# A third layer 0 slot for the first image pair, layer 0 evacuations on ScalarE, halves swapped by chunk, and the first pair's layer 1 chain moved into the second pair

## The edit

Layer 0 of pair 0 uses three slots in turn; the third is two of the three layer 1 banks, which now are one tensor. ScalarE takes some layer 0 evacuations: groups 5, 7, 9, 11 and 13 of pair 0, and groups 3, 5, 7 and 9 of pairs 1 and 2. In pair 0 VectorE takes 24 statistics of pair 1 (12 before) among the groups, and 4 behind them. Pair 0's x1 chain runs among the first groups of pair 1, as it did for later pairs, and the two duos between the pairs move into pair 1, which now has five. A duo is now groups of equal side in two neighbouring chunks, and the halves of the output are swapped in odd chunks (and the last group) rather than in odd groups, so most chunks are stored whole, by one DMA or two. In pairs 1 to 3 an even group with no duo behind it has its moved product finished at once.

```diff
 CHUNKS = PLANE // CHUNK
 PAIR_BUFS = 3
 L0_SLOTS, L1_BANKS = 2, 3
+FIRST_SLOTS = L0_SLOTS + 1
 LOW, HIGH = slice(0, C), slice(C, P)
-DUOS_AFTER = [(0,) * 7, (0, 1, 0, 1, 0, 1, 0), (1,) * 7, (1,) * 7]
-DUOS_BETWEEN = 2
-STATS_AFTER = [(0, 0, 0, 0, 2, 2, 0, 0, 2, 2, 0, 0, 2, 2), (2, 2, 2, 3, 3, 3, 3, 3, 3, 4, 0, 0, 0, 0),
-               (2, 2, 2, 3, 3, 3, 3, 3, 3, 4, 0, 0, 0, 0), (0,) * 14]
-STATS_BETWEEN = (4, 4)
+DUOS_AFTER = [(0,) * 7, (0, 0, 1, 1, 1, 1, 1), (1,) * 7, (1,) * 7]
+STATS_AFTER = [(0, 0, 0, 4, 0, 4, 0, 4, 0, 4, 0, 4, 0, 4), (2, 2, 2, 3, 3, 3, 3, 3, 3, 4, 0, 0, 0, 0),
+               (1, 1, 2, 2, 3, 3, 4, 4, 4, 4, 0, 0, 0, 0), (0,) * 14]
+GROUPS_BY_SCALAR = [(5, 7, 9, 11, 13), (3, 5, 7, 9), (3, 5, 7, 9), ()]
 GATHER_AFTER = 4
...
         w1_diagonals = pairs[PAIR_BUFS - 1][:, 0:TAPS * C].rearrange("p (j c) -> p j c", j=TAPS)
         slots = [ctx.enter_context(nc.psum_tensor(f"slot{s}", [P, GROUP_PIECES, BANK], f32)) for s in range(L0_SLOTS)]
-        l1_banks = [ctx.enter_context(nc.psum_tensor(f"l1_bank{b}", [P, BANK], f32)) for b in range(L1_BANKS)]
+        l1_ps = ctx.enter_context(nc.psum_tensor("l1_ps", [P, L1_BANKS, BANK], f32))
         small_ps = ctx.enter_context(nc.psum_tensor("small_ps", [P, BANK], f32))
         params_loaded, offsets_loaded = sem("params_loaded"), sem("offsets_loaded")
...
         bias_in = column(BIAS)
-        STORE = 3 * 16
+        def swapped(g):
+            return g // CHUNK_GROUPS % 2 == 1 or g == GROUPS - 1
+        def stores_of(j):
+            return sum(1 + swapped(g) for g in {2 * j + (j == CHUNKS - 1), 2 * j})
         def pair(n):
             return pairs[n % PAIR_BUFS]
...
         def shifted_pieces(g):
             return pieces_of(shifted[g // CHUNK_GROUPS], g % CHUNK_GROUPS)
+        def slot_number(t):
+            return t % FIRST_SLOTS if t < GROUPS else t % L0_SLOTS
         def slot_of(t):
-            return slots[t % L0_SLOTS][:, :, 0:PIECE]
-        chains = [("x", 0), ("x1", 0), ("x", 1)]
-        for n in range(2, PAIRS):
+            if slot_number(t) == L0_SLOTS:
+                return l1_ps[:, 0:GROUP_PIECES, 0:PIECE]
+            return slots[slot_number(t)][:, :, 0:PIECE]
+        def by_scalar(t):
+            return t % GROUPS in GROUPS_BY_SCALAR[t // GROUPS]
+        def wait_l0_out(engine, t):
+            scalars = sum(by_scalar(u) for u in range(t + 1))
+            engine.wait_ge(l0_added, t + 1 - scalars)
+            if scalars:
+                engine.wait_ge(l0_evacuated, scalars)
+        chains = [("x", 0)]
+        for n in range(1, PAIRS):
             chains += [("x", n), ("x1", n - 1)]
         chains.append(("x1", PAIRS - 1))
...
         TOTAL = PAIRS * GROUPS
-        duo_after, first = {}, DUOS_BETWEEN
+        duo_after, first = {}, 0
         for n in range(1, PAIRS):
             for i in range(CHUNKS):
                 if DUOS_AFTER[n][i]:
                     duo_after[n, 2 * i] = first
                     first += 1
-        between, leftover, last = range(DUOS_BETWEEN), range(first, TOTAL // 2 - CHUNKS), range(TOTAL // 2 - CHUNKS,
-                                                                                                TOTAL // 2)
+        leftover, last = range(first, TOTAL // 2 - CHUNKS), range(TOTAL // 2 - CHUNKS, TOTAL // 2)
+        def duo_groups(d):
+            n, i = divmod(d, CHUNKS)
+            first_group = n * GROUPS + (4 * (i // 2) + i % 2 if i < CHUNKS - 1 else GROUPS - 2)
+            return first_group, first_group + (2 if i < CHUNKS - 1 else 1)
         piece_order = []
         for d in range(TOTAL // 2):
             steps = ((0, 0), (0, 1), (1, 0), (1, 1)) if d in duo_after.values() else ((0, 0), (1, 0), (0, 1), (1, 1))
-            piece_order += [(2 * d + side, k) for side, k in steps]
+            piece_order += [(duo_groups(d)[side], k) for side, k in steps]
         place = {piece: q for q, piece in enumerate(piece_order)}
         def taken_by_vector(t):
-            return t >= TOTAL - GROUPS and t % 2 == 1
+            return t >= TOTAL - GROUPS and swapped(t % GROUPS)
         def evacuations(q):
-            by_vector = sum(taken_by_vector(t) for t, k in piece_order[:q])
-            return q - by_vector, by_vector
+            vectors = sum(taken_by_vector(t) for t, k in piece_order[:q])
+            return q - vectors, vectors
         def bank_of(t, k):
-            return l1_banks[place[t, k] % L1_BANKS][:, 0:PIECE]
+            return l1_ps[:, place[t, k] % L1_BANKS, 0:PIECE]
         def piece_of(n, g, k):
             return pieces_of(pair(n), g)[:, k, :]
...
         def _(sp):
             def load(n, j):
                 if n >= PAIR_BUFS:
-                    sp.wait_ge(stored[n % PAIR_BUFS][j], STORE * pair_uses(n - PAIR_BUFS))
+                    sp.wait_ge(stored[n % PAIR_BUFS][j], 16 * stores_of(j) * pair_uses(n - PAIR_BUFS))
                 elif n == PAIR_BUFS - 1 and j == 0:
                     sp.wait_ge(w1_placed, 1)
                 sp.dma_start(pair(n)[:, chunk_span(j)], x_pairs[n, :, chunk_span(j)]) \
                     .then_inc(x_loaded[n % PAIR_BUFS][j], 16)
+            def store_groups(n, first, end, done):
+                span = slice(first * GROUP, end * GROUP)
+                if not swapped(first):
+                    sp.dma_start(out_pairs[n, :, span], pair(n)[:, span]).then_inc(done, 16)
+                else:
+                    sp.dma_start(out_pairs[n, LOW, span], pair(n)[HIGH, span]).then_inc(done, 16)
+                    sp.dma_start(out_pairs[n, HIGH, span], pair(n)[LOW, span]).then_inc(done, 16)
             def store(n, j):
-                by_scalar, by_vector = evacuations(2 * GROUP_PIECES * (n * CHUNKS + j + 1))
-                sp.wait_ge(l1_evacuated, by_scalar)
-                if by_vector:
-                    sp.wait_ge(l1_added, by_vector)
-                plain, swapped = (slice(g * GROUP, (g + 1) * GROUP) for g in (2 * j, 2 * j + 1))
+                scalars, vectors = evacuations(1 + max(place[n * GROUPS + g, GROUP_PIECES - 1]
+                                                       for g in (2 * j, 2 * j + 1)))
+                sp.wait_ge(l1_evacuated, scalars)
+                if vectors:
+                    sp.wait_ge(l1_added, vectors)
                 done = stored[n % PAIR_BUFS][j]
-                sp.dma_start(out_pairs[n, :, plain], pair(n)[:, plain]).then_inc(done, 16)
-                sp.dma_start(out_pairs[n, LOW, swapped], pair(n)[HIGH, swapped]).then_inc(done, 16)
-                sp.dma_start(out_pairs[n, HIGH, swapped], pair(n)[LOW, swapped]).then_inc(done, 16)
+                if swapped(2 * j) == swapped(2 * j + 1):
+                    store_groups(n, 2 * j, 2 * j + 2, done)
+                else:
+                    for g in (2 * j, 2 * j + 1):
+                        store_groups(n, g, g + 1, done)
             for rows in (LOW, HIGH):
                 sp.dma_start(params[rows, :], channel_parameters).then_inc(params_loaded, 16)
...
                 if g == 0 and k == 0:
                     act.wait_ge(bias_ready, x1_chain(n) + 1)
                 act.wait_ge(l1_filled, place[t, k] + 1)
+                side = int(swapped(g))
                 nc.scalar.activation(piece_of(n, g, k), bank_of(t, k), ACT.Identity,
-                                     bias=bias1[:, n % 2, t % 2:t % 2 + 1]).then_inc(l1_evacuated, 1)
+                                     bias=bias1[:, n % 2, side:side + 1]).then_inc(l1_evacuated, 1)
+            def layer0(t):
+                n, g = divmod(t, GROUPS)
+                act.wait_ge(bias_ready, x_chain(n) + 1)
+                act.wait_ge(l0_filled, t + 1)
+                nc.scalar.activation(pieces_of(pair(n), g), slot_of(t), ACT.Identity, bias=bias0[:, n % 2, :],
+                                     accum_out=x1_sums[:, n % 2, 0, g:g + 1]).then_inc(l0_evacuated, 1)
             def duo(d):
                 for t, k in piece_order[4 * d:4 * d + 4]:
...
             x_root(0)
             for n in range(PAIRS):
                 for g in range(GROUPS):
+                    if n == 0 and by_scalar(g):
+                        layer0(g)
                     if g > 0:
                         square(n, g - 1)
-                    elif n > 1:
+                    elif n > 0:
                         square(n - 1, GROUPS - 1)
-                    if g == 2 and n > 1:
+                    if g == 2 and n > 0:
                         x1_root(n - 1)
                     if g == 11 and 0 < n < PAIRS - 1:
                         x_root(n + 1)
...
                     at, side = g - g % 2, g % 2
                     if (n, at) in duo_after:
                         for k in range(GROUP_PIECES):
-                            layer1(2 * duo_after[n, at] + side, k)
+                            layer1(duo_groups(duo_after[n, at])[side], k)
+                    if n > 0 and by_scalar(n * GROUPS + g):
+                        layer0(n * GROUPS + g)
                 if n == 0:
```

(68 more changed lines are left out.)

## What the kernel has to compute

```python
# x: (64, 64, 112, 112) float32
def _gn(v, G=32, eps=1e-5):
    g = v.reshape(B_, G, C_ // G, H_, W_)
    m = jnp.mean(g, axis=(2, 3, 4), keepdims=True)
    s = jnp.var(g, axis=(2, 3, 4), keepdims=True)
    return ((g - m) / jnp.sqrt(s + eps)).reshape(v.shape)

def _L0_conv_ref(x, weight, bias, offsets):
    ...
    sampled = x_padded[:, c_idx[:, None, None], h_idx[:, :, None], w_idx[:, None, :]]
    return jnp.einsum('bchw,co->bohw', sampled, weight) + bias[None, :, None, None]

def _L1_conv_ref(x, weights):
    ...
    return jnp.einsum('oc,bchw->bohw', w_full, x)

x = x + _L0_conv_ref(_gn(x), L0_conv_weight, L0_conv_bias, L0_conv_offsets)
x = x + _L1_conv_ref(_gn(x), L1_conv_weights)
```

## Baseline

| what | before |
|---|---|
| time, median of 3 runs (lowest to highest) | 264.33 us (260.67 to 268.36) |
| profiled execution: its time, span of the slowest core | 264.15 us, 262.4 us |
| spans of the 8 cores | 258.2 to 262.4 us |
| TensorE matmul, VectorE, ScalarE busy | 179.4 (68%), 168.1 (64%), 120.2 us (46%) |
| layer 0 evacuation on VectorE, 128x896, x56 | mean 1147 ns |
| square on ScalarE, 128x896, x56 | mean 1041 ns, and 187 ns to read its sum |
| layer 1 evacuation on ScalarE, 128x448, x98 | mean 623 ns |
| statistics on VectorE, 128x448, x112 | mean 614 ns |
| moved by DMA | 69.15 MB, mean 264 GB/s |
| load of a pair's chunk, 896 KB, issue to landing | median 15.4 us |

### Profiler output for the unedited kernel

One profiled execution on the slowest core, in us unless ns is written; L12 is line 12 of the kernel. 1 busy time (PEld: TensorE's weight loads), 2 busy tenths in 40 slices (PEclk: granted clock), 3 DMA queues, 4 the chain that ended last, 5 costly groups with the idle time before them and its releaser, 6 DMA issues.

```text
span 262.4 us, 4026 instructions; the slowest of 8 cores (258.2 to 262.4 us)
## 1 busy us (share of the span) xinstructions
PE 179.4 (68%) x1508; PEld 76.0 (29%) x1508; DVE 168.1 (64%) x415; ACT 120.2 (46%) x221; POOL 41.5 (16%) x48
## 2 busy tenths in 40 slices
PE   0030176665571559869687999987999999969950
PEld 0020032222220224323223444322646433323310
DVE  2978733374849870889997699887647553434540
ACT  1020003333333150456535766665677888775520
POOL 9914600004311000111111100250110000000000
PEclk9999999999999575999999999999799999999995
DMA  6999989999999974089796989999997765479997
GB/s 103 282 316 320 276 284 278 280 322 336 315 341 338 304 296 168 26 230 239 239 256 199 261 253 287 243 310 316 339 316 292 266 215 157 142 234 289 312 309 257
DMA packets 16915, 69.15 MB, mean 264 GB/s; under 512 B 3608, under 2 KB 3736, under 8 KB 16896
## 3 DMA queue, kind: packets, MB, share of 16 engines
q1 hardware_dynamic: 12704, 51.63, 62.5%
q0 software_dynamic: 4032, 17.27, 21.8%
q10 hardware_dynamic: 160, 0.00, 0.0%
HBM read 51.63 MB, written 25.69 MB: 295 GB/s over the span
## 4 chain that ended last, share of the span: by engine, by line
PE 52%; DVE 21%; DMA 16%; issue 3%; ACT 2%; SPq 2%
PE slot L642 20%; PE l_bank L622 15%; DMA pairs<-in_x 13%; PE slot L605 11%; DVE pairs L512 11%; DVE bn L414 5%; DMA out<-pairs 3%; PE slot L606 1%; SPq L242 1%; ACT square_out L310 1%; DVE moments L418 1%; PE l_bank L623 1%; ACT pairs L319 1%; PE slot L643 1%; PE small_ps L687 1%
## 5 line engine op out<-in xcount | busy, mean ns | idle before, releaser
L642 PE MATMUL slot<-pairs,w_plain 64*64 64x448 f32 x224 | 100.7, 575 | 25.1 <-DVE pairs L512 23.6
L643 PE MATMUL slot<-pairs,w_plain 64*64 64x448 f32 x224 | 100.8, 575 | 0.0
L512 DVE TENSOR_SCALAR_CACHE_REDUCE pairs<-slot,minus_bias 128x896 f32<-128x896 f32 x56 | 64.2, 1147 | 55.6 <-PE slot L606 54.6
L606 PE MATMUL slot<-shifted,w_swapped 64*64 64x448 f32 x224 | 98.1, 562 | 0.0
L605 PE MATMUL slot<-shifted,w_swapped 64*64 64x448 f32 x224 | 97.5, 560 | 0.0
L310 ACT ACTIVATE square_out<-pairs,shift_guess 128x896 f32<-128x896 f32 x56 | 58.3, 1041 | 84.9 <-DVE pairs L512 81.0
L622 PE MATMUL l_bank<-pairs,w_scaled 64*64 64x448 f32 x224 | 89.7, 576 | 2.6 <-ACT pairs L319 2.1
L623 PE MATMUL l_bank<-pairs,w_scaled 64*64 64x448 f32 x224 | 89.7, 578 | 0.0
L414 DVE BATCH_NORM_STATS2 bn<-pairs 128x6 f32<-128x448 f32 x112 | 62.6, 614 | 5.7 <-DMA pairs<-in_x 5.6
L319 ACT ACTIVATE pairs<-l_bank,bias 128x448 f32<-128x448 f32 x98 | 56.9, 623 | 13.6 <-PE l_bank L623 13.1
L298 POOL DMA_INDIRECT shifted<-in_x,index x28 | 27.8, 994 | 150.5 <-PE slot L606 133.6
(11 more groups left out here) (76 smaller groups left out, 66.0 us busy)
## 6 DMA issues: line engine op xcount, KB each, us to landing
pairs<-in_x SPq DMA_DIRECT2D x28, 896.0 KB, 15.4
out<-pairs SPq DMA_DIRECT2D x28, 448.0 KB, 3.6
out<-pairs SPq DMA_DIRECT2D x56, 224.0 KB, 4.4
shifted<-in_x,index POOLq DMA_INDIRECT x28, 17.2
params<-in_parameters SPq DMA_DIRECT2D x2, 119.5 KB, 3.6
offs<-in_offsets ACTq DMA_DIRECT2D x2, 0.5 KB, 2.9
```

Of the source, the lines that this page charges most:

```text
L512: V.tensor_scalar(pieces_of(pair(n), g), slot_of(t), minus_bias0[:, n % 2, :], None, ALU.subtract, ALU.add, accum_out=x1_sums[:, n % 2, 0, ...
L606: ins = nc.tensor.matmul(into[LOW, :], weight[HIGH, :], piece[HIGH, :], start=False, stop=True)
L642: nc.tensor.matmul(into[LOW, :], weight[LOW, :], piece[LOW, :], start=True, stop=False)
L643: ins = nc.tensor.matmul(into[HIGH, :], weight[HIGH, :], piece[HIGH, :], start=True, stop=False)
```

## Measured

New time over old: 0.956, so faster.

The changed kernel took 251.64 us (median of 4 runs, 249.38 to 251.96), beside 263.88 us for the kernel before. The ratio is 0.956 with a 95% interval of 0.945 to 0.967; beside the first three experiments it was 0.942 (0.932 to 0.953). The profiled execution took 249.38 us, with a span of 247.6 us on its slowest core.

What follows compares the result with a forecast made beforehand. Pair 3's load, bound by the transfers before it, was to end near 157 us instead of 177.7; pair 3 starts near 161 instead of 182.2 and its 80 us stay, so 264 less 21 is 243 us, range 235 to 252.

Steps and rivals of the forecast that it cites:

- the two sources: Pair 0's layer 0 with a third slot, about 28 us for 44, and less work between pairs, about 8 for 20.
- With a third slot TensorE's own 1.9 us a group bounds pair 0, so 28 us: Pair 0 layer 0: a filling overlaps an evacuation, leaving TensorE's 1.9 us of 3.08 a group; about 28 us for 44.
- four statistics and one chain are left between the pairs: Between pairs 0 and 1, only this VectorE work stays, where 16 statistics and both chains ran in line before.
- The 8 us between the pairs: The gap between pairs 0 and 1 was to shrink to about 8 us from 20.
- Pair 3's load ends near 157 us, and that, not the start, sets the end: Pair 3's load needs 47 MB moved before it; with idle transfer time filled it ends near 157 us, not 177.7.
- all idle transfer time filled: In the stretch before pair 3's load ends, 23 us of idle transfer time were to be filled.
- ScalarE's four groups a pair keep pairs 1 and 2 at 40 us each: In pairs 1 and 2, ScalarE's evacuations give VectorE 4.7 us, enough to keep each pair at 40 us.
- Pair 3 starts at 182.2 us before, with 80 us behind it: Pair 3 was to start near 161 us instead of 182.2, with its 80 us behind that.
- What stands behind pair 3's start stays: The 80 us behind pair 3's start, mostly TensorE with duos, were to stay unchanged.

Runs made afterwards that it cites:

- the first three experiments: Against the changed kernel: pair 0's x1 chain and two duos back between pairs, 257.7 us; no ScalarE layer 0 evacuations in pairs 1 and 2, 252.2; short stores, 243.3.
- short stores: Against the changed kernel, pair 0's stores write only the first 112 columns of each store, leaving out some 5.7 of 6.4 MB; 243.3 us.

## Review

### Why the forecast had the way right and the gain too large

The forecast was 243 us, 21 less than before; the kernel gained 12 us in the first runs (263.9 to 251.6) and 15 in a second series (266.4 to 251.0). Faster was right, and so were the two sources; the size was not.

**The main cause.** The kernel is faster because pair 1's layer 0 starts about 22 us earlier (first evacuation at 82.3 us instead of 104.6, medians over the eight cores of each profile), and two parts of the change do that in about equal shares. With the third PSUM slot alone taken back the kernel took 260.5 us, where on the same chip the changed kernel with later statistics in pair 2, an edit that was worth nothing, took 251.8; with pair 0's layer 1 chain and two duos alone put back between pairs 0 and 1 it took 257.7 instead of 251.0. These 8.7 and 6.7 us are together as large as the whole gain of 266.4 less 251.0, or 15.4. Each is known to a microsecond or two, and no run took the joined stores or ScalarE's evacuations of pair 0 away alone, so a small share of theirs is not excluded. The start reaches the end through pair 3's load: pair 0's layer 1 runs among the groups of pair 1. Pair 0's first store came no earlier in the two traces (102.5 us, 93.8 before), but its last chunk was stored from 133.2 us on instead of 156.9, and pair 3's load, which waits for these stores, ended at 159.4 us instead of 177.7.

**Which step failed.** The mechanism held; two terms of the sum were too good. The forecast's 21 us were those by which pair 3's load would end earlier (at 157 us instead of 177.7); all behind it was to follow unchanged. In the traces of the two slowest cores, before and after, the load ended 18.3 us earlier (at 159.4), pair 3's first evacuation came 17.5 us earlier, and the end 14.8. So 2.4 us were lost at the load's end, 0.8 between it and pair 3's start, and 2.7 behind that start, a term that was put at nothing without a reason. The 12 us of the first runs lie another 3 below; the four runs of the kernel before spread from 260.7 to 268.4 us there.

**"With a third slot TensorE's own 1.9 us a group bounds pair 0, so 28 us."** This step failed in size too, though the sum did not use it. The slot does what was argued: evacuations stood 3.06 us apart with two slots and 1.6 us with three. But only for four groups. Then VectorE, in order, came to the statistics of pair 1, whose first chunk landed at 49.4 us, and stood 3.8 us; from there on four statistics, 2.2 us, behind each odd group paced it. TensorE, its slots full, stood 5.1 us too, until 52.7 us, and behind this stop its granted clock was 0.57 in 52 to 56 us, most of it at the lower of its two levels (1.2 instead of 2.4 GHz): a matmul took 0.95 us at 54 us, and 0.54 before and after. The rows (window, length; PE, PEld, DVE, ACT and POOL busy; granted clock, DMA share, GB/s):

```profile
48.00:52.00 4.00, 0.00 (x0) 0.00 (x0) 2.61 (x5) 0.79 (x2) 0.00 (x0) 1.00 0.97 292
52.00:56.00 4.00, 3.29 (x22) 1.63 (x26) 3.12 (x8) 2.27 (x4) 0.00 (x0) 0.57 0.98 308
```

In the end pair 0 took 38 us, from its first filling at 34.2 to 72.4. Pair 1 was forecast for 73 and started at 80: 20 us won in this trace, not 27. That four statistics and one chain are left between the pairs was miscounted too, as four more stand behind the last group: eight ran in line from 69.6 us. The 8 us between the pairs came out right (72.4 to 80.0).

**"Pair 3's load ends near 157 us, and that, not the start, sets the end."** The mechanism holds, and the size nearly: it ended at 159.4. With most of pair 0's store bytes taken away the load ended at 143.4 to 148.5 us and the kernel took 243.3 us instead of 251.0; pair 2 took 41.5 us instead of 51.5. With pair 3's statistics moved late in pair 2 the time stayed (251.8 us): the wait only moved behind group 9. But the start is not out of it, since it sets when pair 0 is stored: with two slots pair 1 started 12 us later, and pair 3's load ended some 11 us later (165.7 to 169.8 us on five cores, instead of 155.9 to 159.7 on seven). The forecast had all idle transfer time filled; the stretches 90 to 100 and 100 to 120 us were still busy only 0.68 and 0.88. And it left out that pair 3's loads stand in one queue behind pair 0's stores: SyncE waited 17.3 us there for stores to land, 3.4 before. The Trainium skill, "DMA: Bandwidth & Descriptors", section "Issuing engines are not separate DMA queues", says that transfers from SyncE, ScalarE and GpSimd run on the same 16 engines and interleave. The trace agrees: with SyncE's loads and stores and GpSimd's gathers all in flight, the DMA share was 1.01 at 120 to 140 us, and a store took 15.2 us to land where the median of its size (896 KB) is 7.2.

**"ScalarE's four groups a pair keep pairs 1 and 2 at 40 us each."** Right for pair 1 (39.4 us, and 42.1 with VectorE alone), wrong for pair 2 (51.5 us; 45.3 before). The forecast's own load time contradicts it: a pair 2 that starts near 120 us can't finish in 40 if its VectorE must wait for a load that ends near 157; the sum itself went by the load. ScalarE's share in the middle pairs gave nothing that these runs resolve: 252.2 us without it, 251.0 with it.

**"Pair 3 starts at 182.2 us before, with 80 us behind it."** A misread row: the filling at 182.21 us is of pair 2, group 12, released by the evacuation of its group 10. Pair 3's first evacuation before is at 192.8 us, 69.6 us ahead of the span's end. The error shifted both terms and cancelled, but it hid what followed: pair 3's first evacuation stands 15.1 us behind the load's end before and 15.9 after, and not 4.

**"What stands behind pair 3's start stays."** Nearly. Pair 3's first evacuation came 17.5 us earlier (175.3 for 192.8), the span's end 14.8. Its layer 0 kept its 36.2 us to the tenth; from its last evacuation to the end it took 36.2 us instead of 33.4. The last 1.8 of these 2.8 lie behind VectorE's last evacuation (10.4 us instead of 8.6). The stretch behind the last evacuation is longer on every core: 35.3 to 36.8 us in the changed kernel, 33.1 to 34.8 before. Five runs took another part back or moved it, the third slot, the chain, ScalarE's share of the middle pairs, pair 0's stored bytes and pair 3's statistics, and all kept the longer stretch (35.0 to 37.4 us). Later, joined stores are the likely reason, since a chunk now waits for groups of two duos; no run put the stores back alone, so that stays open.

In the two traces pair 1's first evacuation came 20.9 us earlier; pair 1 added 2.8, pair 2 gave 6.2 back to the load, and 2.7 went behind pair 3's start: 14.8 us were left at the end.

### What to carry to other kernels

When a change speeds up the head of a pipeline whose buffers are loaded again later, find the next stretch in which the transfers are full and ask what the load there waits for: here pair 3's load, behind pair 0's stores in one queue, swallowed what pairs 0 and 1 had won beyond it. An engine that works in order and has work on data still being loaded (here VectorE's statistics of the next pair) stops its other work for that load, 3.8 us here; count this before pricing a faster loop by its slowest engine. A term that a forecast leaves unchanged needs a reason as much as one that it changes: here it was 2.7 us of the 6 that the trace fell short. And before a row of a chain is called the start of a stage, count the stage's instructions in the timeline.

### What was not expected of the hardware

Near 66 us, inside a stretch with a DMA share of 0.99, several engines of a core stopped together for nothing that the core's own trace names: in the changed kernel, on its slowest core, VectorE 2.0 us, ScalarE 3.8, GpSimd 1.9, at the end of pair 0. Cores 0 to 3 of that profile show such stops (ScalarE 3.5 to 5.3 us), cores 4 to 7 none. The rows of waits of these three engines:

```profile
DVE pairs L559 <- remote: 2.0, 1, 2.0
...
ACT pairs L366 <- remote: 3.8, 1, 3.8
...
POOL shifted L337 <- remote: 1.9, 1, 1.9
```

With the chain back between the pairs VectorE stood 5.4 us at the same place, and in the kernel before TensorE 1.3 us, as "issue". In 60 to 75 us one packet moved on an instruction queue among 855. The Trainium skill, "Runtime: NRT & Kernel Launch", section "Instruction fetch mechanics", says that engines fetch their instructions in blocks over DMA and that this is mostly hidden. A fetch held up by full transfers would fit these stops, but cores 4, 6 and 7 moved one packet on that queue in the same stretch and did not stop, and no run parted the fetch from other causes; it stays a guess. The stops can decide which core is the slowest: with short stores, and with the later statistics, it was the one core whose TensorE stood 2.8 us there, and it started pair 1 at 90 us, where the cores without such a stop started it at 80.9 to 86.0.
